# Mamba decay differences: one 96-row bf16 product per half of the heads, and the triangle moved to B times C

### Which function is being tuned?

```python
dt = softplus(zxbcdt[..., -NHEADS:] + dt_bias)          # 8 heads
A = -jnp.exp(A_log)
...
def step(h, inp):
    x_t, B_t, C_t, dt_t = inp
    dA = jnp.exp(dt_t * A)[:, :, None, None]
    h = dA * h + dt_t[:, :, None, None] * x_t[..., None] * B_t[:, None, None, :]
    y_t = jnp.einsum('bhpn,bn->bhp', h, C_t) + D_param[None, :, None] * x_t
    return (h, y_t)
```

### Which lines change?

The block of differences becomes one product per half of the heads. cum[s] enters as before through a table of minus ones; cum[t] enters through rows of the same moving tile: the three parts of cs get ones in rows 8 to 15, 40 to 47 and 72 to 79, and the sums themselves are written by DMA into the matching rows and columns of `steps_of`, for two chunks at a time, in two slots. The mask of -1e30 is gone; instead, B times C is multiplied by a 0/1 triangle into SBUF (`triangle`), and the exponent, cut off at 1, is multiplied by that. Buffers are allocated in another order. GpSimd's clearing of cumT's last rows and the mask's copy are gone.

```diff
-        sel = sb("sel", [P, MH * P], BF16)
-        nsel = sb("nsel", [P, MH * P], BF16)
-        mask = sb("mask", [P, 4, P], BF16)
+        steps_of = sb("steps_of", [96, 2, 2, MH * P], BF16)
+        bct = sb("bct", [P, 2, P])
...
+            sp.wait_ge(prep, 1)
+            slots = steps_of[:, :, :, :].rearrange("p u c k -> p (u c) k")
+            sp.dma_start(slots[:, 1:4, :], slots[:, 0:1, :].to_broadcast([96, 3, MH * P])).then_inc(spread, 16)
+            sp.wait_ge(spread, 16)
+            for q in range(NT // 2):
+                if q < 4:
+                    sp.wait_ge(cum_copied, 1)
+                else:
+                    sp.wait_ge(rest_copied, q // 4)
+                if q >= 2:
+
+                    sp.wait_ge(diff, 2 * q - 2)
+                for h in range(MH):
+                    sp.dma_start(steps_of[MH + h:96:32, q % 2, :, h * P:(h + 1) * P],
+                                 cumT[h:96:32, 2 * q * P:(2 * q + 2) * P].rearrange("p (c t) -> p c t", c=2)).then_inc(diagonal[q % 2], 16)
...
             def chunk_differences(ci):
+                q2 = ci // 2
+                if ci % 2 == 0:
+                    pe.wait_ge(diagonal[q2 % 2], 16 * MH * (q2 // 2 + 1))
                 pe.wait_ge(decay, ci + 1)
-                cum = cumT[:, bass.ds(ci * P, P)]
+                cum = cumT[0:96, bass.ds(ci * P, P)]
                 for q in range(2):
-                    pe.matmul(banks[q], cum, nsel[:, q * 512:(q + 1) * 512], start=True, stop=False)
-                    pe.matmul(banks[q], idb[:, :], mask[:, :, :].rearrange("p a b -> p (a b)"), start=False, stop=False)
-                    for h in range(4):
-                        k = 4 * q + h
-                        mm = pe.matmul(banks[q][:, h * P:(h + 1) * P], sel[:, k * P:(k + 1) * P], cum, start=False, stop=(h == 3))
+                    mm = pe.matmul(banks[q], cum, steps_of[:, q2 % 2, ci % 2, q * 512:(q + 1) * 512], start=True, stop=True)
                 mm.then_inc(diff, 1)
...
-                dve.tensor_copy(mask[:, :, :], w("negT").unsqueeze(1).to_broadcast([P, 4, P])).then_inc(prep, 1)
                 dve.memset(cs, 0.0).then_inc(cs_cleared, 1)
+                dve.wait_ge(cs_cleared, 1)
+                for part in range(3):
+                    dve.memset(cs[:, :, 32 * part + MH:32 * part + 2 * MH], 1.0).then_inc(ones_set, 1)
...
-                dve.tensor_copy(sel[:, :], sel32[:, :]).then_inc(prep, 1)
-                dve.tensor_scalar(nsel[:, :], sel32[:, :], -1.0, None, ALU.mult).then_inc(prep, 1)
+                dve.tensor_scalar(steps_of[:, 0, 0, :], sel32[0:96, :], -1.0, None, ALU.mult).then_inc(prep, 1)
...
+            def triangle(ci):
+
+                p = ci % 2
+                dve.wait_ge(turned, ci + 1)
+                dve.wait_ge(xt_ready, ci + 1)
+                dve.tensor_tensor(bct[:, p, :], banks[2 + p][:, DI + 16:DI + 16 + P], w("tri"), ALU.mult).then_inc(triangled, 1)
+
             def mix(b, c):
                 ci = b * 4 + c
                 p = c % 2
+                triangle(ci)
                 dve.wait_ge(decay, ci + 2)
-                bcs = banks[2 + p][:, DI + 16:DI + 16 + P].unsqueeze(1).to_broadcast([P, MH, P])
-
-
-                dve.wait_ge(xt_ready, ci + 1)
-                dve.tensor_tensor(Eb[:, p, :, :], Eb[:, p, :, :], bcs, ALU.mult).then_inc(mixed, 1)
+
+
+                dve.wait_ge(triangled, ci + 1)
+                dve.scalar_tensor_tensor(Eb[:, p, :, :], Eb[:, p, :, :], 1.0, bct[:, p, :].unsqueeze(1).to_broadcast([P, MH, P]),
+                                         ALU.min, ALU.mult).then_inc(mixed, 1)
```

More of the change, by code:

```diff
@@ L105, in fused_macaron_kernel @@
         load_inputs(env, x_in, w_in, own_in)
+        tgate_rnn(env, "r0", weights=True)
+        mamba(env)
         own = dict(env, NT=TPG, X=sb("own_X", [P, TPG, D]), XN=sb("own_XN", [P, TPG, D]),
                    XT=sb("own_XT", [P, TPG * P]), MV=sb("own_MV", [P, TPG, 2]))
-        tgate_rnn(env, "r0", weights=True)
-        mamba(env)
         own.update(attention_tiles(own, ctx), WE=sb("WE", [P, E_COLS]), experts_landed=ctx.enter_context(nc.semaphore("experts_landed")))
@@ L1704, in mamba_scan @@
         raw, steps, act_done, cum_sums, cum_turned, cum_copied = (sem(n) for n in ("raw", "steps", "act_done", "cum_sums", "cum_turned", "cum_copied"))
-        cs_cleared, cum_cleared, logged = sem("cs_cleared"), sem("cum_cleared"), sem("logged")
+        cs_cleared, ones_set, logged = sem("cs_cleared"), sem("ones_set"), sem("logged")
         weights_ready, rest_copied = sem("weights"), sem("rest_copied")
+        spread, diagonal = sem("spread"), [sem(f"diagonal{i}") for i in range(2)]
+        triangled = sem("triangled")
         slanded = sem("slanded")
@@ L1793, in turn_sums @@
                 pe.wait_ge(steps, 14)
-                pe.wait_ge(cs_cleared, 1)
+                pe.wait_ge(ones_set, 3)
                 for q in range(4):
@@ L1800, in sums_copied @@
             def sums_copied():
-                pe.wait_ge(prep, 3)
                 pe.wait_ge(cum_copied, 1)
-                pe.wait_ge(cum_cleared, 1)
             RATES = [turned_rows, cumulative_sums, turn_sums, sums_copied]
@@ L1926, in decays @@
                 act.activation(ry, rt, ACT.Exp).then_inc(act_done, 1)
-                act.wait_ge(prep, 3)
+                act.wait_ge(prep, 1)
             def copy_sums():
@@ L2040, in rates @@
                     normalise(pool, g * TPG + TPG - 1).then_inc(pool_normed, 1)
-                pool.wait_ge(pool_normed, G)
-                pool.memset(cumT[96:P, :], 0.0).then_inc(cum_cleared, 1)
-                pool.wait_ge(cum_cleared, 1)
             def one(b, u, scan, proj):
```

### What does the profiler show before the change?

How to read it: one execution, slowest core, us unless ns; L and a number is a source line. 1 busy time by engine, 2 the same in 40 slices (tenths; PEclk the granted TensorE clock), 3 DMA queues, 4 the chain that set the end, 5 groups by cost and what they waited for, 6 DMA issues and landing times. The chain is left out here.

```text
span 888.4 us, 10729 instructions; the slowest of 8 cores (881.7 to 888.4 us)
## 1 busy us (share of the span) xinstructions
PE 641.7 (72%) x3625; PEld 387.1 (44%) x3625; DVE 545.0 (61%) x1432; ACT 371.8 (42%) x596; POOL 222.4 (25%) x280
## 2 busy tenths in 40 slices
PE   0999768999999969979965524994864516524984
PEld 0885554444444537758832411221442304311543
DVE  5567945777777774537859525943768487324722
ACT  1453446666666633335543500474522422200561
POOL 1100413344443424437417000000433104000000
PEclk9999669999999979999978756897777556756996
DMA  9000000000000000002000042000000000042000
GB/s 285 14 1 0 1 25 1 1 1 1 1 2 1 1 1 1 1 14 82 1 0 1 0 49 22 2 2 1 0 1 0 0 0 1 0 48 24 2 2 12
DMA packets 5311, 13.45 MB, mean 15 GB/s; under 512 B 552, under 2 KB 3848, under 8 KB 4872
## 3 DMA queue, kind: packets, MB, share of 16 engines
q1 hardware_dynamic: 4824, 9.77, 5.7%
q10 hardware_dynamic: 432, 2.99, 1.0%
HBM read 9.25 MB, written 0.26 MB: 11 GB/s over the span
## 5 line engine op out<-in xcount | busy, mean ns | idle before, releaser
L1556 DVE TENSOR_REDUCE a_mx<-PS 128x1 f32<-128x512 f32 (+3 forms) x128 | 67.0, 580 | 58.6 <-PE PS L1396 30.3
L1502 ACT ACTIVATE a_Pb<-PS 128x1024 f32<-128x1024 f32 (+3 forms) x64 | 53.4, 866 | 108.8 <-PE PS L1411 56.3
L1394 PE MATMUL PS<-Ks,Qs 128*128 128x512 bf16 (+3 forms) x128 | 45.9, 398 | 60.3 <-issue 55.0
L1817 PE MATMUL PS<-XT,W 128*128 128x512 f32 (+1 forms) x112 | 61.8, 664 | 0.0
L471 ACT ACTIVATE r_gates<-PS,W 128x256 f32<-128x256 f32 x96 | 41.1, 476 | 46.0 <-PE PS L428 42.8
L1394 PEld LDWEIGHTS PS<-Ks,Qs 128*128 128x128 bf16 x128 | 12.6, 103 | 94.4 <-issue 56.2
L2150 DVE TENSOR_TENSOR XN<-XN,PS 128x1024 f32<-128x1024 f32 x32 | 38.8, 1211 | 20.5 <-ACT ms_xt L1962 17.9
L422 PE MATMUL PS<-XT,W 128*128 128x256 f32 x192 | 49.3, 395 | 1.2 <-DMA own_slot<-own 1.2
L1361 POOL CAST a_ms<-a_mx 128x16 bf16<-128x16 f32 x8 | 1.6, 197 | 185.4 <-DVE a_mx L1556 185.4
L428 PE MATMUL PS<-r_c,W 128*128 128x256 f32 x192 | 47.7, 385 | 0.0
L1969 ACT ACTIVATE XN<-PS 128x1024 f32<-128x1024 f32 x32 | 33.0, 1031 | 23.5 <-PE PS L1849 23.4
(11 more groups left out here) (398 smaller groups left out, 1633.8 us busy)
## 6 DMA issues: line engine op xcount, KB each, us to landing
W<-w ACTq DMA_DIRECT2D x1, 1900.0 KB, 16.2
W<-w SPq DMA_DIRECT2D x1, 1900.0 KB, 19.7
WE<-e SPq DMA_DIRECT2D x1, 1536.0 KB, 11.1
Qs<-a_qparts SPq DMA_DIRECT2D x12, 128.0 KB
Ks<-a_kparts SPq DMA_DIRECT2D x12, 128.0 KB
X<-x ACTq DMA_DIRECT2D x2, 512.0 KB, 7.6
X<-x SPq DMA_DIRECT2D x2, 512.0 KB, 7.2
r_w_raw<-q SPq DMA_DIRECT2D x1, 560.0 KB, 7.6
```

Source lines behind the costliest of these rows:

```text
L1394: mm = pe.matmul(bank[:, 0:cols], Qs[:, h, qt * P:(qt + 1) * P], Ks[:, h, 0:cols], start=True, stop=not causal)
L1502: act.activation(Pb[:, kt % 2, 2 * pair:2 * pair + 2, q0:N], PS[:, 2 * pair:2 * pair + 2, q0:N], ACT.Exp).then_inc(exped, 1)
L1556: take(s, kind, n, lambda bank: dve.tensor_reduce(mx[:, s % 2, qt * JH + j:qt * JH + j + 1], bank[:, 0:cols], AX_X, ALU.max))
L1817: pe.matmul(banks[6 + (7 * v + k) % 2][0:rows, :], env["W"][:, a:a + rows], XT[:, bass.ds(b * N, N)], start=True, stop=True).then_inc(p1_f ...
```

### How long did it take before?

| | |
|---|---|
| median of 3 runs | 888.02 us (887.59 to 889.18) |
| span of the profiled execution | 888.4 us (8 cores: 881.7 to 888.4) |
| PE busy | 641.7 us (72%) |
| DVE busy | 545.0 us (61%) |
| ACT busy | 371.8 us (42%) |
| POOL busy | 222.4 us (25%) |

### What happened to the run time?

Slower: a run takes 1.0% more time than it did.

The changed kernel is slower: the ratio to the kernel before is 1.0105 (95% interval 1.0081 to 1.0129). On the 888.2 us of the kernel before in the same comparison that is 9.3 us, to about 897.5 us. The prediction was 882.5 us, range 873 to 892. A single median of the runs (899.01 us) is pulled up by disturbed ones; the ratio leaves these out.

The account below looks back on a forecast made before the run. TensorE looked like the limit (22.99 of 24 us per batch), with chunks also tied by waits between three engines. A gain of 8 us less 2 us at the start gave 882.5 us, range 873 to 892.

Parts of the forecast that it names:

- 8 us in the scan: Mamba scan: forecast gain of 7 us over seven steady batches and 1 us in the drain.
- TensorE saves 0.85 us per chunk, half of it on the longest loop: Difference block in the scan: 1.27 us falls to about 0.43; two of four blocks count, at most 1.7 us per batch.
- the forecast 1.0 us: Steady batch of four chunks in the scan: net gain of about 1.0 us after the work added on VectorE.
- 2 us for the start: Scan start: allowance of 2 us for eight small DMA between the copied sums and the first product.
- 0.2 to 0.3 us per chunk on VectorE: VectorE in the scan: allowance for the added 128x128 product, partly inside waits, and the large multiply with both inputs in SBUF.
- The way to the other side: the multiply on SBUF alone and GpSimd hold each other up, 0.6 us per chunk, about 893 us: VectorE's chain: mutual blocking adds 0.6 us per chunk and eats the gain, about 893 us; chance of slower overall 0.24.
- The drain gains 1 us: End of the scan, after seven steady batches: a gain of 1 us.

### Why was the prediction wrong?

The forecast was a gain of 6 us: 8 us in the scan, less 2 us at its start. Measured was a loss of 9.3 us (ratio 1.0105, 1.0081 to 1.0129), 15 us from the forecast.

**The main cause is TensorE's clock.** The scan is a loop of 32 chunks in batches of four, and its engines wait for each other. The shorter block of differences made TensorE wait longer for VectorE and GpSimd (0.38, 0.26, 0.29 and 1.15 us within 5 us; the last was 0.54 us before), and after that stretch its granted clock fell from 2.4 to 1.2 GHz in nearly every batch. Four projections that take 1.98 us then took 3.60 us, on the loop's longest path. A steady batch took 23.67 us before, 24.17 us in the changed kernel with the clock at 0.93 on average, and 22.72 us in the one batch in which it stayed at 1.00. The change's gain per batch is thus 0.95 us, and the clock takes 1.45 us, more than all of it. Idle products laid into TensorE's waits, work that nothing uses, kept the clock at 1.00, brought the batch to 22.51 us and the kernel to a ratio of 0.9989: 10.3 us faster than the changed kernel. The Trainium skill, page "TensorE: Matmul & The Clock Gate", section "What's actually happening", says that a monitor sets the clock by how busy TensorE has lately been, so that activity is what releases the throttle. The trace agrees with that: 0.93 with the waits, 1.00 with the idle products in them.

**The second cause is the start.** The prediction allowed 2 us for the eight small DMA ahead of the first product, and no row priced them. Their issue took 0.703 us each in one queue, 5.6 us in a row, and the product started 7.2 us after the first issue. Without them in the first two chunks the kernel is at 1.002, 7.5 us faster than the changed one. With half of them moved to another queue the first product came 2.2 us sooner after the copy of the sums. The clock was at half there, too: on the slowest core 0.50 from 131 to 149 us, where it was 0.91 before.

Both together, idle products and no DMA in the first two chunks, gave 882.0 to 884.3 us in three of four times, near the 882.5 us of the forecast, but of a kernel that the forecast was not about.

Step by step:

- *TensorE saves 0.85 us per chunk, half of it on the longest loop.* The block got 0.88 us shorter, and a batch at full clock gained 0.95 us, near the forecast 1.0 us. What failed is the step from there to the time: the sum priced every product that stays at the duration it had in a batch where TensorE was busy for 22.99 of 24 us, and never asked what the clock does when a tied loop turns freed TensorE time into waits. That the 1.0 us came out is in part luck: with the eight head products per chunk put back in place of the DMA, and only the mask product left out, TensorE saved half as much per chunk (0.43 us), and a batch at full clock still took 22.5 us. So the gain doesn't follow the length of the block as the sum had it; where the path then lies, no run shows.
- *2 us for the start.* Mis-sized: the exponent came 6.7 us later against the copy of the sums. The copy itself started 2.6 us earlier on the slowest cores (126.05 against 128.61 us), 2.3 us on the average of eight, and hid that much of it. The prediction had no term for that. Making the mask had taken 3.81 us on VectorE, which is a likely reason; but the copy's start varies by some 5 us between cores of one execution, so the size is not shown.
- *0.2 to 0.3 us per chunk on VectorE.* The triangle product takes 0.285 us and the large multiply 1.306 in place of 1.211 us, 0.38 us of passes per chunk, some of it in waits. No run takes its share of a batch by itself.
- *The way to the other side: the multiply on SBUF alone and GpSimd hold each other up, 0.6 us per chunk, about 893 us.* This happens: GpSimd's products of 0.61 us took 0.80 and 0.95 us on average. With one input back in PSUM they took 0.61 us again, but the steady batch gained only 0.32 us, 0.08 us per chunk, and the kernel stayed at 1.0093. Over the whole loop it was 3.4 us on the average of the cores, 0.1 us per chunk, with some of the clock's loss in it. The direction was named and the price was far too high. The sum was off as well: 0.6 in place of 0.2 to 0.3 us per chunk turns the 8 us of gain into a loss of 5.6 us, and with 2 us for the start that is about 896, not 893 us. That this lies near the measured 897.5 us is chance, since the time went elsewhere. The Trainium skill, page "SBUF — State Buffer", section "SBUF: two separate sides", says that GpSimd and a VectorE pass with two SBUF inputs take one shared pair of ports as an exclusive lock. The trace agrees: passes of 0.61 us became 1.60 us beside the multiply.
- *The drain gains 1 us.* The last batch itself gained 0.4 us (13.37 against 13.78 us from its first to its last multiply), and the four chunks ahead of it lost 1.6 us (25.66 against 24.02 us), with the clock at 0.80 over 292 to 318 us where it was 1.00 before. With the idle products and without the first DMA they took 22.5 us, and the last batch 12.6 us.

What stays open is what decides whether the clock falls after the long wait. In the changed kernel one batch had the same four waits and kept full clock. With eight head products per chunk in place of the single product, the 1.15 us wait was the only one, and it was followed by half clock in some batches (24.2 us) and not in others (22.5 us). With the idle products in, waits of 0.26 and 0.31 us were left, in one batch also 0.64 us, and the clock held in every batch. So the long wait is the likeliest cause of the fall, and no run shows what else it takes.

### What carries over to other kernels?

When work is taken from TensorE in a loop that is tied to other engines, compute the new waits first, and price the products behind them at half clock too: here one fall of the clock cost 1.45 us and the change gained 0.95 us per batch. Before many small DMA stand ahead of a first use, count their issues: they took 0.7 us each in one queue here. And if a faster TensorE loses time, a run with idle products in its waits tells whether it is the clock.

### What was not expected of the hardware?

- More TensorE work made a kernel faster: 3 to 9 idle products of 256 columns per chunk took 1.15% off the changed kernel's time (ratio 1.0105 to 0.9989).
- The same instruction stream has two batch times in one run, 22.5 and 24.2 us, by whether the clock falls once in it, and the wait ahead of the fall is 1.15 us in both cases.
- The issue of a DMA of 1.5 KB took 703 ns of its queue, with hardly any spread (702 to 837 ns over 128 issues), and the same shape issued by ScalarE took 734 to 1603 ns.
- A VectorE pass that casts 512 columns took 3.81 us where one of 1024 columns took 0.69 us; GpSimd was clearing a buffer for 3.54 us beside it, from the same moment on. No run takes the two apart.
